# Expert tiles of a mixture-of-experts layer added into one token sum in memory

**Trace summary.** One profiled execution on the slowest core, in us unless ns is written; L12 is line 12 of the kernel. 1 busy time (PEld: TensorE's weight loads), 2 busy tenths in 40 slices (PEclk: granted clock), 3 DMA queues, 4 the chain that ended last, 5 costly groups with the idle time before them and its releaser, 6 DMA issues. The chain is left out here.

```text
span 760.9 us, 15197 instructions
## 1 busy us (share of the span) xinstructions
PE 675.3 (89%) x3844; PEld 459.8 (60%) x3846; DVE 446.7 (59%) x1028; ACT 282.8 (37%) x611; POOL 359.8 (47%) x545
## 2 busy tenths in 40 slices
PE   4999788881999999999999999996769799889986
PEld 4744465551777777777777777773435365455543
DVE  6599687771344444444444444445858778778641
ACT  2332465654222222222222222220236455445660
POOL 1033699995444444444444444424235463454620
PEclk9999899995899999999999999996779999999997
DMA  7575488984355433333333332433995897793320
GB/s 235 165 144 107 145 232 263 263 252 130 118 158 156 132 107 102 104 103 103 103 104 104 103 107 96 95 89 110 123 141 123 146 163 142 144 189 88 101 63 28
DMA packets 87972, 102.37 MB, mean 135 GB/s; under 512 B 10895, under 2 KB 77423, under 8 KB 87935
## 3 DMA queue, kind: packets, MB, share of 16 engines
q1 hardware_dynamic: 75058, 70.60, 36.9%
q0 software_dynamic: 10704, 29.24, 15.8%
q10 hardware_dynamic: 2176, 2.10, 0.9%
HBM read 70.33 MB, written 31.52 MB: 134 GB/s over the span
## 5 line engine op out<-in xcount | busy, mean ns | idle before, releaser
L852 POOL DMA_INDIRECT xg<-xn_dram,token x127 | 123.9, 976 | 161.9 <-PE bank L867 159.1
L874 PE MATMUL bank<-w_gu,exT 128*128 x508 | 174.6, 467 | 0.0
L890 PE MATMUL bank<-w_dn,ehT 88*128 x508 | 130.8, 379 | 1.1 <-ACT ehT L923 1.1
L948 DVE TENSOR_TENSOR eh<-bank,esilu 128x176 f32<-128x176 f32 x127 | 43.4, 342 | 142.7 <-ACT esilu L928 142.7
L1308 DVE TENSOR_REDUCE mx<-bank 128x1 f32<-128x512 f32 (+3 forms) x176 | 107.9, 633 | 20.6 <-PE bank L1137 19.9
L890 PEld LDWEIGHTS bank<-w_dn,ehT 88*128 88x128 f32 x508 | 96.2, 190 | 35.0 <-issue 1.5
L1108 POOL DMA_INDIRECT gath<-slots_y_dram,cidx x96 | 92.3, 962 | 37.4 <-issue 24.4
L874 PEld LDWEIGHTS bank<-w_gu,exT 128*128 128x128 f32 x508 | 88.9, 195 | 27.5 <-issue 1.0
L1255 ACT ACTIVATE pt<-bank 128x512 f32<-128x512 f32 x128 | 75.8, 597 | 65.5 <-PE bank L1158 55.5
L928 ACT ACTIVATE esilu<-bank 128x176 f32<-128x176 f32 x127 | 40.3, 318 | 134.9 <-PE bank L874 134.9
L923 ACT ACTIVATE ehT<-bank 88x256 f32<-88x256 f32 x127 | 48.3, 380 | 102.3 <-PE bank L883 102.3
(11 more groups left out here) (148 smaller groups left out, 967.1 us busy)
## 6 DMA issues: line engine op xcount, KB each, us to landing
slots_y_dram<-ey SPq DMA_DIRECT2D x127, 128.0 KB, 1.7
qk_parts_dram<-front SPq DMA_DIRECT2D x24, 256.0 KB, 2.7
front<-qk_parts_dram SPq DMA_DIRECT2D x48, 128.0 KB, 3.4
w_dn<-in_down_w_dram SPq DMA_DIRECT2D x4, 1408.0 KB
w_gu<-in_gate_w_dram SPq DMA_DIRECT2D x16, 352.0 KB, 4.0
w_gu<-in_up_w_dram SPq DMA_DIRECT2D x16, 352.0 KB, 4.4
q_second<-qk_parts_dram SPq DMA_DIRECT2D x24, 128.0 KB, 7.4
k_second<-qk_parts_dram SPq DMA_DIRECT2D x24, 128.0 KB, 8.4
```

The source lines that it names most:

```text
L852: pool.indirect_dma_start(out=xg[:, b, :], out_offset=None, in_=shared.xn_dram, in_offset=bass.IndirectOffsetOnAxis(ap=token[:, b:b + 1], ...
L874: mm = pe.matmul(psGU[b][:, 0:2 * M].rearrange("p (g m) -> p g m", g=2), xT[:, b, k, :], w_gu[:, :, bass.ds(e, 1), k, :].rearrange("p g e ...
L890: mm = pe.matmul(psY[b][:, 0:D], hT[:, b, k, :], w_dn[:, bass.ds(e, 1), k, :].rearrange("p e n -> p (e n)"), start=(k == 0), stop=(k == 1))
```

**Starting point.**

- profiled execution: 762.75 us
- its span: 760.9 us
- mean granted TensorE clock: 0.948
- TensorE busy: 675.3 us, 89%
- VectorE busy: 446.7 us, 59%
- ScalarE busy: 282.8 us, 37%
- GpSimd busy: 359.8 us, 47%
- gathers of x rows (L852): 127, mean 976 ns of GpSimd
- gathers of slot rows (L1108): 96, mean 962 ns of GpSimd

**Reference program.**

```python
xn = _layernorm(x, axis=-1)
# attention: 16 heads of 16, rope, causal softmax, Wo
# experts:
scores = jax.nn.sigmoid(xf @ w_router)
combine = jnp.zeros((T, E)).at[jnp.arange(T)[:, None], topk_idx].add(topk_w)   # 6 of 32, by group-limited top-k
g = jnp.einsum('th,ehm->etm', xf, gate_w)
u = jnp.einsum('th,ehm->etm', xf, up_w)
eo = jnp.einsum('etm,emh->eth', jax.nn.silu(g) * u, down_w)
routed = jnp.einsum('te,eth->th', combine, eo)
shared = jax.nn.silu(xf @ sh_gate_w) * (xf @ sh_up_w) @ sh_down_w
x = x + attention(xn) + (routed + shared)
```

**Patch.** The router scores of a token are stored beside its normalised row (256 + 32 values), so that one gather brings both. VectorE multiplies the score of the tile's expert in with the gate. The tile's output is then added by an indirect accumulating transfer of GpSimd to the rows of its tokens in `sums`, which begins as the shared expert's output. Each such transfer waits for the one ahead. Empty slots go to 128 spare rows, and have token number 0 for the gather. `xg` and `ey` have four buffers in place of two. x is no longer added in the dense stage: attention loads `sums` and x, two token tiles at a time, and adds them.

```diff
-    shared.xn_dram = dram("xn_dram", [T, D])
-    shared.slots_y = dram("slots_y_dram", [SLOT_TILES * P, D])
-    shared.shared_y = dram("shared_y_dram", [T, D])
+    shared.xn_dram = dram("xn_dram", [T, D + E])
+    shared.sums = dram("sum_dram", [T + P, D])
...
+            sp.wait_ge(sig_done, 1)
+            sp.dma_start(shared.xn_dram[:, D:D + E].rearrange("(t p) e -> p t e", p=P), scores[:]).then_inc(shared.scores_stored, 16)
...
-            for j in range(TOPK):
-                ins = dve.tensor_tensor(wide[:, j], onehot[:, j], scores[:], ALU.mult)
-            link(ins)
-            link(dve.tensor_reduce(topw[:].rearrange("p t j -> p j t"), wide, AX.X, ALU.add))
...
-                sp.dma_start(xres[:, b, :], A["x"][bass.ts(t, P), :]).then_inc(xres_in[b], 16)
...
-                sp.wait_ge(y_summed, t + 1)
-                sp.dma_start(shared.shared_y[bass.ts(t, P), :], yout[:, b, :]).then_inc(y_stored[b], 16)
+                sp.wait_ge(y_ready, t + 1)
+                sp.dma_start(shared.sums[bass.ts(t, P), :], yout[:, b, :]).then_inc(y_stored[b], 16)
...
-                pool.tensor_tensor(yout[:, b, :], yout[:, b, :], xres[:, b, :], ALU.add).then_inc(y_summed, 1)
...
-            dve.tensor_copy(shared.slot_token[:], psList[:, 0:P])
+            dve.tensor_scalar(shared.slot_token[:], psList[:, 0:P], -1.0, 0.0, ALU.add, ALU.max)
+            dve.wait_ge(part3, NT)
+            dve.tensor_scalar(rest[:, 0:P], psList[:, 0:P], 0.5, shared.spare_row[:], ALU.is_lt, ALU.mult).then_inc(spare_found, 1)
+            dve.wait_ge(spare_found, 1)
+            dve.scalar_tensor_tensor(out=shared.slot_row[:], in0=psList[:, 0:P], scalar=-1.0, in1=rest[:, 0:P], op0=ALU.add, op1=ALU.add)
...
-            def store(j, b):
-                sp.wait_ge(y_copied, j + 1)
-                sp.dma_start(shared.slots_y[bass.ts(j, P), :], y[:, b, :]).then_inc(y_stored[b], 16)
...
+            def gather(j):
+                wait(pool, h_ready, j - UNROLL + 1)
+                pool.indirect_dma_start(out=xg[:, j % UNROLL, :], out_offset=None, in_=shared.xn_dram,
+                                        in_offset=bass.IndirectOffsetOnAxis(ap=slot_token[:, j:j + 1], axis=0)).then_inc(x_in[j % UNROLL], 16)
+
+            def add(j):
+
+                pool.wait_ge(y_copied, j + 1)
+                wait(pool, y_added[(j - 1) % 2], 16 * ((j + 1) // 2))
+                pool.indirect_dma_start(out=sums, out_offset=bass.IndirectOffsetOnAxis(ap=slot_row[:, j:j + 1], axis=0),
+                                        in_=y[:, j % UNROLL, :], in_offset=None, compute_op=ALU.add).then_inc(y_added[j % 2], 16)
+
+            for j in range(2):
+                gather(j)
+            for s in range(N + 4):
+                if s + 2 < N:
+                    gather(s + 2)
+                if s >= 4:
+                    add(s - 4)
...
-                dve.tensor_tensor(h[:, b, :], psGU[b][:, M:2 * M], silu[:, b, :], ALU.mult).then_inc(h_ready, 1)
+                dve.scalar_tensor_tensor(out=h[:, b, :], in0=psGU[b][:, M:2 * M],
+                                         scalar=xg[:, c % UNROLL, D:D + E][:, bass.ds(e, 1)], in1=silu[:, b, :],
+                                         op0=ALU.mult, op1=ALU.mult).then_inc(h_ready, 1)
...
+                wait(dve, y_added[b], 32 * use - 16 if c % UNROLL < 2 else 32 * use)
+                dve.tensor_copy(y[:, c % UNROLL, :], psY[b][:, 0:D]).then_inc(y_copied, 1)
...
+                    dve.reg_load(number[c % 2], tile_expert[0:1, bass.ds(s, 1)])
...
-            def load_base(t):
-                wait(sp, combined, t - 1)
-                sp.dma_start(base[:, t % 2, :], shared.shared_y[t * P:(t + 1) * P, :]).then_inc(base_in[t % 2], 16)
+            def load_base(n):
+                wait(sp, combined, n - 1)
+                for i, rows in enumerate((shared.sums, A["x"])):
+                    sp.dma_start(base[:, n % 2, i, :].rearrange("p (c n) -> p c n", c=2),
+                                 rows[2 * P * n:2 * P * (n + 1), :].rearrange("(c p) n -> p c n", p=P)).then_inc(base_in[n % 2], 16)
...
-                for j in range(TOPK):
-                    pool.indirect_dma_start(out=gath[:, b, j, :], out_offset=None, in_=shared.slots_y,
-                                            in_offset=bass.IndirectOffsetOnAxis(ap=idx[:, b, j:j + 1], axis=0)).then_inc(gathered[b], 16)
...
-                ins = dve.scalar_tensor_tensor(out=a, in0=gath[:, t % 2, j, :], scalar=topw[:, t, j:j + 1],
-                                               in1=base[:, t % 2, :] if j == 0 else a, op0=ALU.mult, op1=ALU.add)
...
+                dve.tensor_tensor(acc[:, n % 4, :], base[:, n % 2, 0, :], base[:, n % 2, 1, :], ALU.add).then_inc(combined, 1)
```

More of the change, by code:

```diff
@@ L165, in ffn_attention_program @@
         shared.ident = constant(shared, "ident")
-        shared.topw = sb(whole, "topw", [P, NT, TOPK])
-        shared.slot = sb(whole, "slot", [P, NT, TOPK], U32)
         shared.front = sb(whole, "front", [P, HEADS * SEQ])
@@ L180, in ffn_attention_program @@
             shared.slot_token = sb(ffn, "slot_token", [P, P], U32)
+            shared.slot_row = sb(ffn, "slot_row", [P, P], U32)
+            shared.spare_row = sb(ffn, "spare_row", [P, 1])
             shared.place = sb(ffn, "place", [P, 2, NT, TOPK], F16)
@@ L190, in ffn_attention_program @@
             shared.weights_in, shared.down_in = sem(ffn, "weights_in"), sem(ffn, "down_in")
+            shared.scores_stored = sem(ffn, "scores_stored")
             with ExitStack() as dense:
@@ L201, in route_block @@
 def route_block(nc, shared):
-    A, bank, ident, topw, slot = shared.A, shared.bank, shared.ident, shared.topw, shared.slot
+    A, bank, ident = shared.A, shared.bank, shared.ident
     w_gu, w_dn, ws_gu, ws_dn, w_qkv = shared.w_gu, shared.w_dn, shared.ws_gu, shared.ws_dn, shared.w_qkv
@@ L248, in route_block @@
         slotf = front([P, NT, TOPK])
+        slot = front([P, NT, TOPK], U32)
         own = sb("own", [P, 1])
@@ L288, in _ @@
             sp.wait_ge(xn_ready, NT)
-            sp.dma_start(shared.xn_dram.rearrange("(t p) n -> p t n", p=P), x[:]).then_inc(xn_stored, 16)
+            sp.dma_start(shared.xn_dram[:, 0:D].rearrange("(t p) n -> p t n", p=P), x[:]).then_inc(xn_stored, 16)
             sp.wait_ge(xn_stored, 16)
+            sp.wait_ge(sig_done, 1)
+            sp.dma_start(shared.xn_dram[:, D:D + E].rearrange("(t p) e -> p t e", p=P), scores[:]).then_inc(shared.scores_stored, 16)
             for e in range(0, E, 8):
@@ L293, in _ @@
             sp.wait_ge(shared.dense_in, 16 * (3 + HC))
+            sp.wait_ge(shared.scores_stored, 16)
         @block.gpsimd
@@ L418, in _ @@
             dve.tensor_copy(shared.row16[:], constant(shared, "row"))
-            dve.tensor_scalar(shared.token[:], constant(shared, "steps"), constant(shared, "tile"), None, ALU.add)
+            dve.tensor_scalar(shared.token[:], constant(shared, "steps"), constant(shared, "tile"), 1.0, ALU.add, ALU.add)
+            dve.tensor_scalar(shared.spare_row[:], constant(shared, "tile"), float(T + 1), None, ALU.add)
             dve.wait_ge(sig_done, 1)
@@ L530, in dense_block @@
         hT = front([P, 2, HC, P])
-        xres = front([P, 2, D])
         rot = front([P, 2, 2 * D])
@@ L545, in dense_block @@
         number = sb("number", [P, 2])
-        waited, waited_sp = sem("waited"), sem("waited_sp")
-        copied, xres_in = sem("copied"), [sem(f"xres_in{b}") for b in range(2)]
+        waited, waited_sp, copied = sem("waited"), sem("waited_sp"), sem("copied")
         tile_ready, place_found, number_ready, place_ready, listed = (
@@ L552, in dense_block @@
         v_done, v_copied = sem("v_done"), sem("v_copied")
-        y_done, y_ready, y_summed = (sem(s) for s in ("y_done", "y_ready", "y_summed"))
+        y_done, y_ready, spare_found = (sem(s) for s in ("y_done", "y_ready", "spare_found"))
         parts_stored = [sem(f"parts_stored{i}") for i in range(2)]
@@ L568, in _ @@
         def _(sp):
-            def load_x(t, b):
-                wait(sp, y_summed, t - 1)
-                sp.sem_inc(waited_sp, 1)
-                sp.dma_start(xres[:, b, :], A["x"][bass.ts(t, P), :]).then_inc(xres_in[b], 16)
             def load_experts(t):
@@ L595, in body @@
             def body(t, c, g):
-                load_x(t, c % 2)
                 load_experts(t)
@@ L611, in _ @@
         def _(pool):
[L612 to L617, removed]
-                pool.tensor_tensor(yout[:, b, :], yout[:, b, :], xres[:, b, :], ALU.add).then_inc(y_summed, 1)
             def body(t, c, g):
                 b = c % 2
-                if not is_first(t):
-                    add_x(t - 1, (c - 1) % TPB, g if c else g - 1)
                 wait(pool, listed, t - 1)
@@ L635, in _ @@
             tiles(pool, body)
-            add_x(NT - 1, TPB - 1, NT // TPB - 1)
         @block.tensor
@@ L774, in _ @@
             dve.wait_ge(listed, NT)
```

(110 more changed lines are left out.)

**After the run.** Change in run time: +32.5%.

The kernel takes 1008.42 us (median of 4 runs, 1004.7 to 1010.36) against 760.21 us before (758.22 to 765.02). The ratio is 1.325, with a 95% interval of 1.317 to 1.333: slower by about 248 us, and outside the range of 800 to 955 us.

What follows compares the result with a forecast made beforehand. The prediction took the chain of accumulations, each waiting for the one ahead, to bound the expert stage: 127 rounds of 3.7 us, 150 us more than now. 758.6 + 150 - 38 = 871 us, between 800 and 955.

Steps and rivals of the forecast that it cites:

- the price of one accumulation: Expert stage: a gather's 2.81 us to landing, 0.1 us for reading and 0.80 us to start, a round of 3.7 us.
- 0.1 us: Expert stage: an estimate, without a row, for an accumulation also reading the rows that it writes.
- half a microsecond more: Expert stage: an accumulation dearer by this much was said to add 64 us to the kernel.
- The restart of 0.8 us: Expert stage: GpSimd needs 0.80 us to start a transfer after its release, taken from a gather that TensorE released.
- The gather inside the round: Expert stage: the next gather is issued during the accumulation's flight and was said to be free.
- The savings: Dense stage, attention and routing: work dropped or moved was to save together 38 us.
- 20 us: Ahead of the expert stage: some 15 us from the addition of x and some 5 us from routing.
- the 5 us put down for the weights' multiplications in routing: Routing: the weights' own multiplications were to give some 5 us.
- against 15: Dense stage: GpSimd's addition of x goes, saving some 15 us, perhaps partly kept by transfers.
- the 18 us counted: Attention: gathers, weighted sums and base-row waits go; 18 us of 27 counted, since other operand loads may hold waits.

**Why the prediction found the cause but not the size.**

**The main cause.** The kernel became slower because the 127 accumulations, the indirect transfers by which GpSimd adds a tile's output to the sum in memory, form a chain: each starts only when the one ahead has landed, and a round, from one start to the next, takes 4.6 us where TensorE needed 2.52 us a tile. With two sums, in which an accumulation waits only for the one two tiles ahead, the kernel took 826.1 us in place of 1008.4 us, so this wait costs 182 us. The prediction named this chain as what would bound the kernel, and that held.

**The step that failed: the price of one accumulation.** The prediction made a round of 3.7 us from a gather's 2.8 us to landing, "0.1 us" for reading the rows that are written, and 0.8 us to start the next. Measured were 3.8 us to landing and a round of 4.59 us, the first one left out. That is 127 x 0.89 = 113 us of the 137 us by which 871 us fell short. Part of the price was in no term of the sum: GpSimd needs 1.59 us to issue an accumulation and 0.99 us for a plain scatter or a gather. How much of these 0.60 us delays the landing was not tried apart. With the accumulation made a plain scatter, waits unchanged, the round was 3.23 us and the kernel 842 us, so accumulating rather than writing is worth 166 us here. The prediction did say that no row had the price of that reading and that half a microsecond more would add 64 us, and yet put it at 0.1 us without a reason. The term for it should have been 1.0 us: 4.59 - 2.8 - 0.8.

The Trainium skill, "DMA: Bandwidth & Descriptors", section "Anatomy of one DMA — SWDGE (gpsimd) path", fits the time of one transfer with about 2.0 us plus bytes over 436 GB/s. For 128 KB that is an estimate of 2.3 us. The plain scatter agrees, at 2.4 us; the gather of 128 KB in the kernel before, at 2.8 us, is above it, and the accumulation, at 3.8 us, doesn't agree.

**The restart of 0.8 us held.** The prediction took the time that GpSimd needs to start a transfer after its release from a gather that TensorE had released. From landing to the next start it was about 0.8 us both with the accumulation (4.57 - 3.8) and with the plain scatter (3.23 - 2.4). Between two transfers that wait for nothing, GpSimd leaves only 0.30 us.

**The gather inside the round is nearly free, as said,** while the chain is the limit: the rounds at the end of the stage, which have no gather in them, are 4.4 to 4.5 us and the others 4.6 us. Without the chain it is not free. With two sums GpSimd is the next limit, at 0.99 + 1.59 + twice 0.30 = 3.19 us a tile, and the kernel is still 8.1% slower than the one before. This second limit stood in no sentence of the prediction. With two sums and a plain scatter in place of the accumulation a tile takes 2.57 us, and the kernel took 753 us, beside 767 us of the kernel before (one run each).

**The savings were 29 us where 38 us were counted.** Ahead of the expert stage 11.9 us were gained against 20 us. Of the 5 us put down for the weights' multiplications in routing, for which no row was given, 2.6 us came: TensorE's first product with the q, k, v weights starts at 78.7 us in place of 81.3. The other 9.3 us stand against 15: GpSimd lost the addition of x, 1.1 us a tile, but the share of the transfer engines there rose from 0.79 to 0.87, and SyncE stores the scores besides. Which of the two kept the rest was not tried. Attention gained 16.8 us against the 18 us counted. The two waits for base rows, 27.4 us in the chain of waits before, are gone from it; two long waits for the row maxima, 12.8 and 11.6 us before, remain there (start, duration, what, in the chain of waits of the kernel after):

```profile
801.74 10.21 DMA max_dram<-negm
...
817.83 10.85 DMA max_dram<-negm
...
846.23 0.66 PE bank L1155 x4
...
856.44 0.66 PE bank L1155 x4
...
866.64 0.66 PE bank L1155 x4
```

Here the same step of TensorE, once for each group of four heads, returns every 10.2 us. In the kernel before it came 15.8 and 15.0 us after the one ahead where base rows were waited for:

```profile
595.18 0.66 PE L1178 MATMUL bank<-const,oT 128*128 128x128 f32 x4
611.00 0.66 PE L1178 MATMUL bank<-const,oT 128*128 128x128 f32 x4
...
648.90 0.66 PE L1178 MATMUL bank<-const,oT 128*128 128x128 f32 x4
663.93 0.66 PE L1178 MATMUL bank<-const,oT 128*128 128x128 f32 x4
```

So waits of 13.0 and 14.4 us on the chain had held TensorE up by only some 5 us each; other groups have distances of about 13 to 14.5 us in both kernels. These two waits make up about 10 of the 16.8 us, and where the rest came from was not traced, so it is in part luck that the 18 us came out so nearly. Whether the earlier load or the absence of the 96 gathers ended the waits for base rows was not tried apart.

**What the sum left out.** The first accumulation took 11.2 us to land, and the first round was 14 us in place of 4.6 us, some 9.5 us once. At 167.8 us SyncE issues 24 loads of attention operands in one burst, which the kernel before had spread between its stores, one every 2.5 us. The first accumulation probably stood behind them: from 175.3 to 189.2 us, just ahead of it, the time of all packets in flight adds up to 1.13 of the 16 transfer engines' time. It was not tested, and was the same in all variants (14 us). With the 113 us of the rounds and the 9 us of savings too many, these 9.5 us make up about 132 of the 137 us.

**TensorE's clock is a consequence.** In the expert stage its mean granted clock fell from 0.99 to 0.86, between the full level of 2.4 GHz and the lower of 1.2 GHz, in a stretch in which TensorE waited 168 us for gathered rows. TensorE's busy time in the whole kernel rose from 675 to 767 us with it, and none of that rise shows in the pace: two or three finished tiles lay ready at nearly every accumulation, and the round was made of landing, issue included, and restart.

**What to carry to other kernels.**

A transfer that has to wait for the one ahead costs its whole round: issue, landing and restart. Multiply that by the number of links before counting any saved work; here 127 rounds of 4.6 us outweighed 96 gathers and 96 weighted sums that had mostly run beside TensorE. If tiles must be accumulated in memory, give neighbours separate sums, and price the accumulation on GpSimd as a transfer of its own kind, not as a gather. Here that brought 1008 us down to 826 us and not to the 760 us of the kernel before, since GpSimd's time to issue two transfers a tile was the next limit.

**What the runs showed of the hardware.**

- An accumulating indirect transfer of 128 rows of 1,024 bytes kept GpSimd 1.59 us and landed 3.8 us after its start. The plain one to the same rows took 0.99 and 2.4 us. With rows of 512 bytes the accumulation took 1.59 and 3.3 us.
- The software queue had 24384 packets with accumulation and 12192 without, for the same 35.39 MB: 48 for a gather or a plain scatter of 128 rows and 144 for an accumulation. With rows of 512 bytes it still had 24384. The Trainium skill, "Collectives: The Full Stack", section "The bandwidth ceiling: the fold count and why AG ≠ RS ≠ AR", says of the collective ReduceScatter that its add isn't dear for its arithmetic but because it reads two sources, with a read descriptor for each. The packet counts here point the same way, though by three times and not by one read more; how they divide into reads and writes no row shows.
- Two accumulations to different sums, 3.2 us apart, landed no later than one alone, 3.8 us.
- GpSimd started an indirect transfer about 0.8 us after the landing that it waited for, and 0.30 us after the end of the one ahead where it waited for nothing.
